# Prefix stage of a retention and feed-forward kernel: twelve load buffers, another grouping of the sum M, a later load of Wv, two output staging buffers

## The diff under test

Loads: the twelve prefix pairs get a place each (in the buffers AB, EB, HB and xnT, the last two of which hold nothing else yet), so no load waits for a buffer, and the two first chunks of the core's own rows are loaded once pair 0 has been normalised. The casting loads of Wv, the k and v biases and Wk are issued when the eleventh pair (number 10 of 0 to 11) has landed.

Sum: row block 5, the diagonal part of 7 and row block 6 are summed with the tiles, in the unused columns of banks 7, 4 and 5, and the column sum goes to the unused columns of bank 2. Only row block 3 is summed afterwards. The evictions and transposes are put in another order to fit, and the loads of Wq, Wg and so on are issued after row block 3 is summed (the seventh signal of `p_m`; before, after row block 7, the ninth).

Output: s has two staging buffers with a semaphore each; ScalarE writes one only when the store before last has landed, and the load of the second half of w2 into AB waits for the stores from the buffer that lies in it.

```diff
--- before.py
+++ after.py
@@ -136,7 +136,7 @@
     gmS = HB[:, 12288:14336].bitcast(F32)
     btS = HB[:, 14336:16384].bitcast(F32)
     tS = EB[:, 0:1024]
-    sstg = EB[:, 1024:2048]
+    sstg = [EB[:, 1024:2048], AB[:, 12288:14336].bitcast(F32)]
     As = EB[:, 2048:2560].bitcast(BF16)
     AsT = EB[:, 2560:3072].bitcast(BF16)
     S = EB[:, 3072:3584]
@@ -145,11 +145,13 @@
     Sbd3 = Sbd.rearrange("p (h n) -> p h n", n=128)
     boS = EB[:, 4096:5120]
 
-    xpb = [HB[:, 4096:8192].bitcast(F32), AB[:, 0:4096].bitcast(F32),
-           AB[:, 4096:8192].bitcast(F32), EB[:, 0:2048], HB[:, 0:4096].bitcast(F32)]
+    xpb = ([HB[:, 4096:8192].bitcast(F32), HB[:, 0:4096].bitcast(F32)]
+           + [AB[:, 4096 * k:4096 * k + 4096].bitcast(F32) for k in range(4)]
+           + [EB[:, 0:2048], EB[:, 2048:4096]]
+           + [xnT[:, 4096 * k:4096 * k + 4096].bitcast(F32) for k in range(4)])
     TP = [AB[:, 10240 + 1024 * k:11264 + 1024 * k] for k in range(6)] + [
         EB[:, 0:512].bitcast(BF16), EB[:, 512:1024].bitcast(BF16)]
-    zS = sstg
+    zS = sstg[0]
     mB = As
 
     b2S = EB[:, 3072:4096]
@@ -180,14 +182,14 @@
 
     l_cst, l_bkv, l_bg, l_bo = SEM("consts_in"), SEM("bkv_in"), SEM("bgb_in"), SEM("bo_in")
     l_b2 = SEM("b2_in")
-    l_xp = [SEM("xpre%d_in" % k) for k in range(5)]
+    l_xp = [SEM("xpre%d_in" % k) for k in range(NPP)]
     l_x0 = SEM("xpre_first_in")
     l_xs = [SEM("xseg0_in"), SEM("xseg1_in")]
     l_wv, l_wk, l_wq, l_wg, l_wo = (SEM("wv_in"), SEM("wk_in"), SEM("wq_in"), SEM("wg_in"),
                                     SEM("wo_in"))
     l_w1a, l_w1c, l_w2c = SEM("w1a_in"), SEM("w1_cast"), SEM("w2_cast")
     l_w1r, l_w2g, l_w2o, l_w2h = SEM("w1r_in"), SEM("w2g_in"), SEM("w2o_in"), SEM("w2h_in")
-    l_ss = SEM("s_stored")
+    l_ss = [SEM("s0_stored"), SEM("s1_stored")]
     l_x = [SEM("x0_in"), SEM("x1_in")]
     l_s = [SEM("s0_in"), SEM("s1_in")]
     l_out = [SEM("out0_stored"), SEM("out1_stored")]
@@ -231,22 +233,20 @@
 
     def sp_prog(e):
         def xpre_pair(pr):
-            e.dma_start(out=xpb[pr % 5], in_=xpre[:, 2048 * pr:2048 * pr + 2048]
-                        ).then_inc(l_xp[pr % 5], 16)
+            e.dma_start(out=xpb[pr], in_=xpre[:, 2048 * pr:2048 * pr + 2048]
+                        ).then_inc(l_xp[pr], 16)
 
         e.dma_start(out=xpb[0][:, 0:1024], in_=xpre[:, 0:1024]).then_inc(l_x0, 16)
         e.dma_start(out=cS[:, :], in_=cst[:, :]).then_inc(l_cst, 16)
         e.dma_start(out=xpb[0][:, 1024:2048], in_=xpre[:, 1024:2048]).then_inc(l_xp[0], 16)
         for pr in range(1, NPP):
-            if pr >= 5:
-                e.wait_ge(a_xh, 2 * (pr - 5) + 2)
             xpre_pair(pr)
 
         def x_chunk(c):
             e.dma_start(out=xg[c % 2], in_=xseg[:, 1024 * c:1024 * c + 1024]
                         ).then_inc(l_xs[c % 2], 16)
 
-        e.wait_ge(a_xh, 2 * 10 + 2)
+        e.wait_ge(a_xh, 2)
         x_chunk(0)
         x_chunk(1)
         e.wait_ge(a_xn, 1)
@@ -265,15 +265,16 @@
             if i >= 2:
                 o = i - 2
                 e.wait_ge(g_s, o + 1)
-                e.dma_start(out=s_scr[128 * o:128 * o + 128, :], in_=sstg).then_inc(l_ss, 16)
+                e.dma_start(out=s_scr[128 * o:128 * o + 128, :], in_=sstg[o % 2]).then_inc(l_ss[o % 2], 16)
         e.wait_ge(d_as, NC)
         e.wait_ge(p_pv, 4 * NC)
+        e.wait_ge(l_ss[1], 8 * NC)
         e.dma_start(out=AB[:, :], in_=w2b[:, 16384:32768]).then_inc(l_w2h, 16)
         e.wait_ge(p_o, 2 * NC)
         e.dma_start(out=WGO[:, 8192:16384], in_=w2b[:, 8192:16384]).then_inc(l_w2o, 16)
         e.wait_ge(a_sb, 2 * NC)
         e.dma_start(out=b2S, in_=b2b[:, :]).then_inc(l_b2, 16)
-        e.wait_ge(l_ss, 16 * NC)
+        e.wait_ge(l_ss[0], 8 * NC)
 
         def again(q):
             n, c0 = q // 2, 512 * (q % 2)
@@ -296,21 +297,20 @@
 
 
     def pool_prog(e):
-        e.memset(Sbd, 0.0).then_inc(g_ms, 1)
-        e.wait_ge(l_xp[0], 16 * 3)
+        e.wait_ge(l_xp[NPP - 2], 16)
         e.dma_start(out=W3[:, 0:8192], in_=Wv[:, :]).then_inc(l_wv, 16)
         e.dma_start(out=HB[:, 8192:10240], in_=bkv[:, :]).then_inc(l_bkv, 16)
         e.dma_start(out=W3[:, 8192:16384], in_=Wk[:, :]).then_inc(l_wk, 16)
-        e.wait_ge(a_xh, NPT)
+        e.wait_ge(d_pe, 2)
+        e.tensor_copy(mB.rearrange("p (d n) -> p d n", n=128),
+                      mcol[:, :].unsqueeze(2).broadcast_to([128, NDM, 128])).then_inc(g_mb, 1)
+        e.wait_ge(g_mb, 1)
+        e.memset(Sbd, 0.0).then_inc(g_ms, 1)
         e.wait_ge(g_ms, 1)
         e.memset(Kp4[0:64, :, 1, :], 0.0).then_inc(g_ms, 1)
         e.wait_ge(g_ms, 2)
         e.memset(Kp4[64:128, :, 0, :], 0.0).then_inc(g_ms, 1)
-        e.wait_ge(g_ms, 3)
-        e.wait_ge(d_pe, 3)
-        e.tensor_copy(mB.rearrange("p (d n) -> p d n", n=128),
-                      mcol[:, :].unsqueeze(2).broadcast_to([128, NDM, 128])).then_inc(g_mb, 1)
-        e.wait_ge(p_m, 9)
+        e.wait_ge(p_m, 7)
         e.dma_start(out=W3[:, 16384:24576], in_=Wq[:, :]).then_inc(l_wq, 16)
         e.dma_start(out=WGO[:, 0:8192], in_=Wg[:, :]).then_inc(l_wg, 16)
         e.dma_start(out=HB[:, 10240:16384].bitcast(F32), in_=bgb[:, :]).then_inc(l_bg, 16)
@@ -319,7 +319,7 @@
         e.wait_ge(p_tp, 8)
         e.dma_start(out=W1A[:, :], in_=w1[:, 0:8192]).then_inc(l_w1a, 16)
         e.wait_ge(l_bg, 16)
-        e.wait_ge(g_mb, 1)
+        e.wait_ge(g_ms, 3)
         for i in range(1, NC + 2):
             a, o = i - 1, i - 2
             if a < NC:
@@ -346,7 +346,7 @@
                 e.wait_ge(g_gb, min(a + 1, NC))
                 if o == 0:
                     e.wait_ge(l_bo, 16)
-                e.tensor_tensor(sstg, sstg, boS, ALU.add).then_inc(g_s, 1)
+                e.tensor_tensor(sstg[o % 2], sstg[o % 2], boS, ALU.add).then_inc(g_s, 1)
 
 
     BN = [1, 1, 2, 4, 4, 4, 4, 2, 2]
@@ -429,8 +429,6 @@
 
 
 
-        v.wait_ge(l_cst, 16)
-        v.tensor_copy(cB[:, :], cS[:, C_SQ:C_SQ + NPT]).then_inc(d_cb, 1)
         for b in range(len(BN)):
             n = 0 if b >= 4 else 11
             for k in range(BN[b]):
@@ -439,8 +437,8 @@
                 if jt == 0:
                     v.wait_ge(l_x0, 16)
                 elif jt == 1 or jt % 2 == 0:
-                    v.wait_ge(l_xp[pr % 5], 16 * (pr // 5 + 1))
-                src = xpb[pr % 5][:, 1024 * (jt % 2):1024 * (jt % 2) + 1024]
+                    v.wait_ge(l_xp[pr], 16)
+                src = xpb[pr][:, 1024 * (jt % 2):1024 * (jt % 2) + 1024]
                 step(v.bn_stats(bnst[:, 12 * kk:12 * kk + 6], src[:, 0:512]))
                 if n < 11:
                     scale_step(b - 1, n)
@@ -457,6 +455,9 @@
             while n < 11:
                 scale_step(b - 1, n)
                 n += 1
+            if b == 0:
+                v.wait_ge(l_cst, 16)
+                v.tensor_copy(cB[:, :], cS[:, C_SQ:C_SQ + NPT]).then_inc(d_cb, 1)
             if b < 3 or b == len(BN) - 1:
                 for n in range(11):
                     scale_step(b, n)
@@ -464,12 +465,35 @@
 
         v.wait_ge(p_m, 1)
         v.tensor_copy(MS(0, 0, 512), bank[0]).then_inc(d_pe, 1)
-        v.wait_ge(p_m, 2)
+        v.wait_ge(p_m, 3)
+        v.tensor_copy(mcol[:, :], bank[2][:, 448:456]).then_inc(d_pe, 1)
         v.tensor_copy(MS(1, 128, 448), bank[2][:, 0:448]).then_inc(d_pe, 1)
         v.wait_ge(p_m, 5)
-        v.tensor_copy(mcol[:, :], bank[7][:, 0:NDM]).then_inc(d_pe, 1)
-        v.tensor_copy(MS(2, 256, 384), bank[4][:, 0:384]).then_inc(d_pe, 1)
-
+        v.tensor_copy(MS(5, 640, 384), bank[7][:, 0:384]).then_inc(d_pe, 1)
+        v.wait_ge(p_m, 6)
+        v.tensor_copy(MS(2, 256, 384), bank[4][:, 0:384])
+        v.tensor_copy(MS(6, 768, 128), bank[4][:, 384:512]).then_inc(d_pe, 1)
+        v.wait_ge(p_m, 7)
+        v.tensor_copy(MS(3, 384, 320), bank[0][:, 0:320]).then_inc(d_pe, 1)
+        v.wait_ge(p_tr, 1)
+        v.tensor_copy(MS3[:, 1:8, 0:128],
+                      bank[6].bitcast(BF16)[:, 0:896].rearrange("p (b n) -> p b n", n=128)
+                      ).then_inc(d_pe, 1)
+        v.wait_ge(p_tr, 3)
+        v.tensor_copy(MS3[:, 3:8, 256:384],
+                      bank[2].bitcast(BF16)[:, 0:640].rearrange("p (b n) -> p b n", n=128)
+                      ).then_inc(d_pe, 1)
+        v.wait_ge(p_tr, 7)
+        v.tensor_copy(MS3[:, 4:8, 384:512],
+                      bank[4].bitcast(BF16)[:, 0:512].rearrange("p (b n) -> p b n", n=128)
+                      ).then_inc(d_pe, 1)
+        v.wait_ge(l_bkv, 16)
+        v.tensor_scalar(bkd, bkd, cS[:, C_KD:C_KD + 1], None, ALU.mult).then_inc(d_bk, 1)
+        for ns in range(2):
+            v.wait_ge(p_z, ns + 1)
+            v.scalar_tensor_tensor(zS[:, 512 * ns:512 * ns + 512], bvB[:, 512 * ns:512 * ns + 512],
+                                   cS[:, C_SUM:C_SUM + 1], bank[ns], ALU.mult, ALU.add
+                                   ).then_inc(d_zs, 1)
 
         v.wait_ge(l_xs[0], 16)
         bn(xg[0], 8)
...
```

(112 more changed lines are left out.)

## The computation

```python
def _layernorm(x, eps=1e-5):
    m = jnp.mean(x, axis=-1, keepdims=True)
    v = jnp.var(x, axis=-1, keepdims=True)
    return (x - m) / jnp.sqrt(v + eps)
...
# x is (2, 8192, 1024) f32; 16 heads of 64; mask[i, j] = 0.99 ** (i - j) for i >= j, else 0
Q, K, V = heads(xn @ Wq + bq), heads(xn @ Wk + bk), heads(xn @ Wv + bv)
scores = einsum('bhsd,bhtd->bhst', Q, K) / sqrt(64)
retained = merge(einsum('bhst,bhtd->bhsd', scores * mask, V))
normed = layernorm(retained) * gamma + beta
s = normed * sigmoid(xn @ Wg + bg) @ Wo + bo
...
h = gelu(xn @ w1 + b1)             # 1024 -> 4096
f = h @ w2 + b2                    # 4096 -> 1024
out = x + s * silu(f)              # xn = layernorm(x)
```

## The kernel as it stood

| | |
|---|---|
| median of 3 runs | 943.91 us (943.68 to 944.58) |
| the profiled execution | 944.28 us |
| its span on the slowest core (core 4) | 942.7 us |
| spans of the 8 cores | 930.9 to 942.7 us |
| TensorE matmul busy | 880.8 us, 93% |
| VectorE, ScalarE, GpSimd busy | 409.9, 318.0, 129.2 us |
| moved by DMA | 100.80 MB, mean 107 GB/s |

### Its profile

How to read it: one execution, slowest core, us unless ns; L and a number is a source line. 1 busy time by engine, 2 the same in 40 slices (tenths; PEclk the granted TensorE clock), 3 DMA queues, 4 the chain that set the end, 5 groups by cost and what they waited for, 6 DMA issues and landing times.

```text
span 942.7 us, 16126 instructions; the slowest of 8 cores (930.9 to 942.7 us)
## 1 busy us (share of the span) xinstructions
PE 880.8 (93%) x5956; PEld 469.8 (50%) x5956; DVE 409.9 (43%) x846; ACT 318.0 (34%) x503; POOL 129.2 (14%) x79
## 2 busy tenths in 40 slices
PE   1574999999999999999998999999999999999997
PEld 0232646666666666666643444444444444444443
DVE  4752435777777777776660014300342004310143
ACT  1252203445555545455542410143102421033210
POOL 0000100244333333443230000000000000000000
PEclk9777999999999999999998999999999999999999
DMA  8369299743554454333277613400233003310132
GB/s 266 142 155 181 67 169 230 161 91 91 106 114 96 94 123 100 92 68 82 55 253 258 249 34 104 130 2 1 67 111 91 1 1 100 114 54 1 33 103 90
DMA packets 24557, 100.80 MB, mean 107 GB/s; under 512 B 2720, under 2 KB 2848, under 8 KB 19872
## 3 DMA queue, kind: packets, MB, share of 16 engines
q1 hardware_dynamic: 21168, 69.88, 22.6%
q0 software_dynamic: 3312, 29.89, 17.8%
HBM read 110.76 MB, written 31.46 MB: 151 GB/s over the span
## 4 chain that ended last, share of the span: by engine, by line
PE 86%; DMA 6%; DVE 3%; issue 2%; ACT 1%; POOL 0%; DVEq 0%; SPq 0%; ACTq 0%; POOLq 0%
PE ring L832 53%; PE psc L832 16%; PE pR L832 15%; DMA AB<-xpre 3%; DMA s_scr<-EB 2%; DVE bnst L444 1%; PE ring L1021 1%; DMA cS<-cst 1%; PE ring L909 1%; ACT WGO L741 1%; DMA HB<-xpre 1%; PE ring L978 1%; DVE bnst L448 1%; ACT W L741 0%; POOL EB L349 0%
## 5 line engine op out<-in xcount | busy, mean ns | idle before, releaser
L832 PE MATMUL ring<-xnT,W 128*128 128x128 bf16 (+1 forms) x1792 | 231.5, 289 | 4.5 <-ACT EB L719 4.5
L832 PEld LDWEIGHTS ring<-xnT,W 128*128 128x128 bf16 x1792 | 134.1, 98 | 97.7 <-issue 8.6
L729 ACT ACTIVATE HB<-ring,cS 128x512 bf16<-128x512 f32 x128 | 87.8, 687 | 127.7 <-PE ring L832 127.7
L646 DVE TENSOR_TENSOR EB<-psc,EB 128x512 f32<-128x512 f32 x16 | 11.1, 692 | 273.6 <-PE psc L832 273.6
L832 PE MATMUL ring<-W,xnT 128*128 128x512 bf16 x512 | 118.5, 379 | 2.2 <-ACT xnT L667 2.1
L827 ACT ACTIVATE EB<-EB 128x512 f32<-128x512 f32 x32 | 20.1, 630 | 204.6 <-DVE EB L646 204.6
L832 PEld LDWEIGHTS ring<-W,xnT 128*128 128x128 bf16 x512 | 49.1, 98 | 59.1 <-issue 3.4
L676 ACT ACTIVATE AB<-ring,cS 128x128 bf16<-128x128 f32 x128 | 36.5, 368 | 98.1 <-PE ring L832 98.1
L832 PE MATMUL ring<-WGO,xnT 128*128 128x512 bf16 x256 | 60.5, 379 | 0.0
L832 PE MATMUL psc<-WGO,HB 128*128 128x512 bf16 x256 | 57.9, 379 | 0.0
L832 PE MATMUL psc<-AB,HB 128*128 128x512 bf16 x256 | 57.9, 379 | 0.0
(11 more groups left out here) (153 smaller groups left out, 1043.6 us busy)
## 6 DMA issues: line engine op xcount, KB each, us to landing
HB<-xseg SPq DMA_DIRECT2D x16, 512.0 KB, 4.7
s_scr<-EB SPq DMA_DIRECT2D x16, 512.0 KB, 2.9
w2b<-w POOLq DMA_DIRECT2D x8, 1024.0 KB, 8.2
EB<-xseg SPq DMA_DIRECT2D x32, 256.0 KB, 3.5
EB<-s_scr SPq DMA_DIRECT2D x32, 256.0 KB, 3.7
out<-EB SPq DMA_DIRECT2D x32, 256.0 KB, 2.1
w1b<-w POOLq DMA_DIRECT2D x6, 1024.0 KB, 8.5
W<-w1b SPq DMA_DIRECT2D x1, 6144.0 KB, 23.7
```

What stands on the lines that cost most here:

```text
L646: v.tensor_tensor(z, bank[4 + q % 4], b2S[:, c0:c0 + 512], ALU.add).then_inc(d_z, 1)
L729: a.activation(HB[:, 512 * lt:512 * lt + 512], ring[hslot(k)][:, :], AF.Gelu, bias=cS[:, C_B1 + lt:C_B1 + lt + 1]).then_inc(a_h, 1)
L832: return t.matmul(o, l, r, start=start, stop=stop, skip_group_check=True)
```

## A guess before measuring

The prediction took TensorE to be starved at the start by late prefix loads, not the limit there. Gains of 19 (sum), 7 (stretch behind it) and 5 us (second staging buffer) made 31 us, giving 912.5 us, range 905 to 922.

## Timing with the edit

The kernel now needs 3.6% less time.

| | before | after |
|---|---|---|
| median, us | 944.25 (943.68 to 945.02) | 910.44 |
| ratio, with its 95% interval | | 0.964 (0.9624 to 0.9657) |
| span of the slowest core, us | 942.7 | 909.0 |
| spans of the 8 cores, us | 930.9 to 942.7 | 905.2 to 909.0 |
| TensorE matmul busy, us | 880.8 | 868.8 |

The kernel is 33.8 us faster (944.25 - 910.44), 3.6%. One of its timed runs, 1056.97 us, had the granted clock at 0.83 to 0.86 on one die and is left out of the comparison. In the 40 slices of the page (22.7 us each) TensorE is at 9 tenths from the third one on, where it was from the fifth, and the 8 that the kernel before has near 500 us, in the row of TensorE and in that of its clock, is gone from both.

What follows compares the result with a forecast made beforehand.

Steps and rivals of the forecast that it cites:

- TensorE is starved at the start, and gets its tiles 19 us earlier: Prefix sum: with a place for each pair nothing delays loads; sum with the tiles ends near 77.5 us, 19 us earlier.
- The 1.9 us for a tile: Prefix sum on TensorE: 1.56 us per tile at full clock becomes 1.9 us with the 768 added columns.
- the half clock of the first tiles: Start of the prefix sum: some 2.5 us at the half clock, on top of 38 us for twenty tiles.
- The stretch behind the sum shrinks from 19 to 12 us, 7 us of gain: After the sum: row block 3 (6.64 us), product (3.45 us), about 2 us of transposes and evictions remain; 7 us less.
- The second staging buffer is worth 5 us: Later, at the eviction of s: TensorE's one 4.5 us wait behind a slow store goes, a little clock returns; 5 us.
- the return of the clock: Around the wait for the eviction of s: a little of the clock's 0.93 comes back, within the 5 us.
- The strongest way to the other side: Start: unbroken prefix loads starve each other, casting loads of Wv and Wk land after 115 us; 950 us; slower: chance 0.02.

## Looking back

### Why the prediction was right

I had forecast 912.5 us (905 to 922), and 910.44 us was measured, 33.8 us under the kernel before.

**The main cause of the gain is that all the small loads (the prefix pairs and the first two chunks of the core's own rows) now go out at once and ahead of the casting loads of Wv and Wk (f32 in DRAM, bf16 in SBUF), so that the tiles arrive in time.** It takes both halves, a buffer ("place") for every pair and the order, as four kernels show:

| the changed kernel, with its loads | us |
|---|---|
| as they are: twelve places, casting loads from 41.0 us | 910.44 |
| five places, casting loads behind all the small loads | 927.08 |
| five places, casting loads ahead of the last pair, as before | 931.63 |
| twelve places, casting loads from 16.8 us | 931.89 |

With five places the order alone is worth 4.6 us, and with early casting loads twelve places are worth nothing (931.89 against 931.63 us); together they are worth 21.2 us. In the kernel before, the DMA engines were idle from 30 to 40 us for want of a place; the last pair waited for its place until 62.5 us, went out 2 us behind the casting loads and took 18.90 us to land. With those held back behind it, it took 4.83 us.

Point by point:

- *TensorE is starved at the start, and gets its tiles 19 us earlier.* Right. The sum with the tiles was to end near 77.5 us and ended at 76.59 us instead of 96.40. The 1.9 us for a tile were 1.88 us, and the half clock of the first tiles, put at 2.5 us, cost 2.6 us (40.2 us for 20 tiles). What the forecast didn't say is how much hangs on the order: it named the places as the cure, and with the same places and casting loads from 16.8 us the gain is gone.
- *The stretch behind the sum shrinks from 19 to 12 us, 7 us of gain.* The stretch did (115.51 - 96.40 = 19.1 us to 88.15 - 76.59 = 11.6 us), but it is no gain of its own: once the tiles are in time TensorE has to do the row blocks on either side of that line. With the old grouping and the new loads the sum ended at 69.89 us, the first product at 89.01 us against 88.15, and the kernel took 912.10 us against 910.44, with overlapping intervals of their ratios: 1.7 us at most. The 19 and the 7 us are one term of 26 us, and the supply of tiles carries it; 27.4 us were measured.
- *The second staging buffer is worth 5 us.* The right wait, but undersized. With one buffer the changed kernel took 918.34 us, 7.9 us more: TensorE waits 4.9 us, and behind the wait its granted clock over 10 us is 0.67, with 29 matmuls done where 48 fit. I had put the return of the clock at half a microsecond; what the wait leaves of the 7.9 us is 3 us (2 to 3 us core by core).
- *Not counted:* 1.1 us on VectorE, which takes the statistics of two chunks ahead of an eviction, and 0.5 us on the read of w1, on core 4 alone. Thus 27.4 + 7.9 - 1.6 = 33.7 us, the difference of the spans (942.7 - 909.0). That it fits to a tenth is luck, since the 7.9 us are not known so well. And that the total came within 2.1 us of the forecast owes nothing to errors that cancel: 26 us were 27.4, and 5 us were 7.9 less 1.6.
- *The strongest way to the other side, loads of eight cores that starve each other, with Wv in after 115 us.* It didn't happen: core 4 got 302 to 354 GB/s in each stretch of 5 us between 10 and 45 us, and Wv, issued at 41.0 us, landed at 60.6 us, 24 us before its first use at 84.7 us. The Trainium skill ("HBM Reference", Specifications (TRN2)) gives an effective share of about 358 GB/s for each core when both cores of a pair stream. The trace agrees, staying just under it while all eight cores load. It is no ceiling for one core, though: in the kernel before, core 4 moved 368 GB/s from 520 to 530 us, while core 5 moved 125.

One number tells nearly all of the runs: the end of the first product with Wv, on the core whose profile was taken, against the kernel's time.

| kernel | sum ends | first product ends | kernel time | difference |
|---|---|---|---|---|
| changed | 76.59 | 88.15 | 910.44 | 822.3 |
| changed, old grouping | 69.89 | 89.01 | 912.10 | 823.1 |
| changed, five places, casts behind the last pair and the chunks | 83.67 | 104.42 | 927.08 | 822.7 |
| changed, loads put back | 98.06 | 109.61 | 931.63 | 822.0 |
| changed, casts early | 97.47 | 109.03 | 931.89 | 822.9 |
| changed, one staging buffer | 77.40 | 88.95 | 918.34 | 829.4 |
| before (one staging buffer) | 96.40 | 115.51 | 944.25 | 828.7 |
| before, casts behind the last pair (one staging buffer) | 79.27 | 111.18 | 940.66 | 829.5 |

The last column is constant within 1.1 us for the five kernels with two staging buffers, and within 0.8 us for the three with one, where it is 6.6 us higher in the mean: the start stage and the staging buffer are two separate gains, and nothing in between gives anything back.

The end of the sum alone misleads about the two halves. In the kernel before, with its five places and its own grouping, the casting loads held behind the last pair brought the end of the sum from 96.40 to 79.27 us (17.1 us), and with the twelve places it came to 69.89 us (9.4 us more). But with five places the hold alone gave only 4.0 us of the kernel's time (940.66 us), because the next small load, the first chunk of the core's own rows, then ran beside the casts, took 25.79 us and stopped VectorE ahead of evictions that TensorE waited 10.6 us for. With that load ahead of the casts too, the new grouping and order of evictions and the two staging buffers, the five places gave 927.08 us, since Wv then came late (6.0 us of wait) and the tiles still did in part. What the twelve places buy is thus in good part order: all small loads can go out first, and the casting loads still start early, at 41 us.

Left open: whether with twelve places still later or split casting loads would do better, and what makes a small load so slow beside casting loads. Neither was tried.

### What to carry to other kernels

Look at which loads run at the same time, not only at when a load is issued: a large casting load that nobody needs yet can starve small loads that everybody waits for, and it only has to start after them. When a stage is bound by supply, moving compute from behind it into it shows a shorter tail in the trace, but gains little once the supply is repaired (here at most 1.7 us for a tail shorter by 7.5); count the two as one term. Count what a wait costs with the clock that it leaves behind: 4.9 us of wait cost 7 to 8 us here. And if one engine executes in program order, put a wait for a load behind the evictions that another engine needs.

### What the runs showed of the hardware

- Small loads beside casting loads: a pair of 1 MB took 18.90 us (20.76 in another run) beside the casting loads of Wv and Wk and 4.83 to 4.91 us without them; a chunk of 0.5 MB took 25.79 us beside them and 5.39 us without. Wv (2 MB in bf16, read as 4 MB) took 17.6 to 22.0 us in these runs. The small load got far less than half: 1 MB in 18.90 us are 55 GB/s, while the core moved 183 GB/s. The Trainium skill ("DMA: Bandwidth & Descriptors", Queues, rings and completion order) says that each DMA engine goes round-robin between the queues that have work, packet by packet. The trace fits in that both queues go on, Wv landing at 79.7 us and the pair at 81.4; how large the packets of each were, and so what share the rule would give, these traces don't show.

```profile
62.00:81.00 19.00, 13.62 (x119) 7.33 (x117) 2.48 (x13) 7.36 (x7) 0.44 (x1) 0.86 0.98 183
```

(This is core 4 of the kernel before, in the stretch of the last pair; the last three numbers are clock, DMA share and GB/s.)

- The GB/s of the profile count a casting load by the bf16 that it writes. The whole kernel shows it: of the 100.80 MB moved all but the stores of s and of the output (8.39 MB each) come from DRAM, that is 84.0 MB, yet 110.76 MB were read. The 26.7 MB in excess are about the bf16 that the casting loads write: five weights of 2.1 MB, w1 and w2 of 8.4 MB, 27.3 MB in all.

```profile
HBM read 110.76 MB, written 31.46 MB: 156 GB/s over the span
65.00:70.00 5.00, 5.00 (x54) 3.08 (x53) 0.00 (x0) 0.00 (x0) 0.00 (x0) 1.00 0.99 162
```

- So while casting loads run the DMA engines are as busy and the counted rate falls, but what is read hardly does. In the changed kernel only Wk is under way from 65 to 70 us: 162 GB/s counted at a share of 0.99, so an estimated 324 GB/s read, about what the plain loads got (302 to 354). With the casts early it was 210 and 215 GB/s counted at shares of 0.95 and 0.96, then 333 GB/s at 1.00 when they were over. By the same estimate the slow pair above had 55 of some 310 GB/s read. Starting casting loads early doesn't use idle bandwidth; it takes it from the small loads.
- A pause of 4.9 us of TensorE costs 7 to 8 us: behind it the mean granted clock is 0.67 of full speed over 10 us, that is, a part of them at the lower of the two levels (1.2 and 2.4 GHz), though TensorE is busy in 8.94 of the 10.
